# Layer-0 attention: maxima in half tiles on alternating banks, PV four tiles behind, every second tile multiplied in plain fp32

**Profile.** How to read it: one execution, slowest core, us unless ns; L and a number is a source line. 1 busy time by engine, 2 the same in 40 slices (tenths; PEclk the granted TensorE clock), 3 DMA queues, 4 the chain that set the end, 5 groups by cost and what they waited for, 6 DMA issues and landing times.

```text
span 3995.2 us, 49904 instructions
## 1 busy us (share of the span) xinstructions
PE 3621.0 (91%) x16896; PEld 2836.7 (71%) x16896; DVE 1988.8 (50%) x2296; ACT 1831.2 (46%) x2551; POOL 1176.7 (29%) x571
## 2 busy tenths in 40 slices
PE   8777799999999999999887777999999999999998
PEld 7544477777777787787675444777777777877876
DVE  5555432155555456455555554321555554554555
ACT  3566642255345355354235666422553453553542
POOL 5555664200200200201255556642002002002012
PEclk9888899999999999999998888999999999999999
DMA  5111033500200201100251110335002002011002
GB/s 173 29 30 30 13 106 109 176 22 22 80 22 16 85 19 46 59 27 22 73 173 29 30 30 13 106 111 174 22 22 80 22 16 85 21 46 56 27 22 74
DMA packets 190931, 231.72 MB, mean 58 GB/s; under 512 B 23697, under 2 KB 132241, under 8 KB 190673
## 3 DMA queue, kind: packets, MB, share of 16 engines
q1 hardware_dynamic: 190672, 228.36, 18.3%
HBM read 181.64 MB, written 33.82 MB: 54 GB/s over the span
## 4 chain that ended last, share of the span: by engine, by line
issue 72%; POOL 25%; PE 2%; SPq 0%; POOLq 0%; DVE 0%; DMA 0%; ACT 0%; DVEq 0%
POOL pl L1264 10%; POOL gl L1264 8%; POOL qwl L1264 4%; POOL cl L1264 1%; PE ps L634 1%; PE ps L636 1%; PE ps L635 1%; POOL x L1347 0%; POOL act L1321 0%; SPq L450 0%; DMA graw<-in_wq_dram 0%; PE ps L701 0%; POOL rstd L1278 0%; POOLq L1267 0%; POOL vw L1295 0%
## 5 line engine op out<-in xcount | busy, mean ns | idle before, releaser
L1027 ACT ACTIVATE ph<-ps 128x512 fp32r<-128x512 f32 x768 | 457.6, 599 | 808.5 <-PE ps L773 808.5
L1397 DVE TENSOR_TENSOR pl<-ps,ph 128x512 fp32r<-128x512 f32 (+1 forms) x832 | 599.8, 728 | 395.4 <-ACT ph L1027 393.5
L1264 POOL TENSOR_TENSOR gl<-graw,gh 128x1024 fp32r<-128x1024 f32 (+1 forms) x204 | 422.4, 2071 | 1177.0 <-ACT gh L1027 1177.0
L1611 DVE TENSOR_REDUCE nmax<-ps 128x1 f32<-128x1536 f32 x256 | 450.0, 1758 | 383.9 <-PE ps L636 383.9
L1264 POOL TENSOR_TENSOR pl<-e,ph 128x1024 fp32r<-128x1024 f32 x192 | 455.3, 2378 | 313.4 <-ACT ph L1106 313.2
L1264 POOL TENSOR_TENSOR qwl<-qraw,qwh 128x1024 fp32r<-128x1024 f32 x64 | 152.5, 2383 | 1271.3 <-ACT qwh L1027 1271.3
L1027 ACT ACTIVATE gh<-graw 128x1024 fp32r<-128x1024 f32 (+1 forms) x204 | 188.5, 924 | 673.1 <-PE ps L636 631.8
L773 PE MATMUL ps<-ident,e 128*128 128x128 f32 x3072 | 456.9, 272 | 6.2 <-ACT e L1193 6.2
L773 PEld LDWEIGHTS ps<-ident,e 128*128 128x128 f32 x3072 | 379.7, 140 | 109.3 <-ACT e L1193 11.6
L1193 ACT ACTIVATE e<-ps,nmax 128x1536 f32<-128x1536 f32 x256 | 394.2, 1540 | 90.0 <-DVE nmax L1611 90.0
L1472 DVE TENSOR_REDUCE nm<-ps 128x1 f32<-128x1024 f32 x256 | 313.0, 1223 | 210.4 <-PE ps L727 209.5
(11 more groups left out here) (176 smaller groups left out, 6776.3 us busy)
## 6 DMA issues: line engine op xcount, KB each, us to landing
graw<-in_wo_dram SPq DMA_DIRECT2D x80, 512.0 KB, 3.4
qraw<-in_wq_dram SPq DMA_DIRECT2D x64, 512.0 KB, 4.1
craw<-in_ctxT_dram SPq DMA_DIRECT2D x32, 512.0 KB, 3.6
graw<-in_w_kv_dram SPq DMA_DIRECT2D x48, 256.0 KB, 2.7
graw<-in_wq_dram SPq DMA_DIRECT2D x16, 512.0 KB, 4.6
qp<-qh SPq DMA_DIRECT2D x128, 64.0 KB, 2.0
graw<-in_wbase_dram SPq DMA_DIRECT2D x16, 512.0 KB, 3.4
graw<-in_w_kv_dram SPq DMA_DIRECT2D x16, 512.0 KB, 4.0
```

What stands on the lines that cost most here:

```text
L1027: return sc.activation(o, i, ACT.Copy, scale=scale)
L1264: return po.tensor_tensor(o, i, h.bitcast(F32), ALU.subtract)
L1397: return v.tensor_tensor(o, i, h.bitcast(F32), ALU.subtract)
L1611: v.tensor_reduce(nmax[:, j % 2, t:t + 1], ps[:, s_bank(j, t):s_bank(j, t) + 3, :].rearrange("p a n -> p (a n)"), X, ALU.max, negate=True) ...
```

**Timings so far.**

| what | us |
|---|---|
| median of three | 3997.94 |
| the profiled execution | 3997.01 |
| its span, first to last instruction | 3995.2 |
| PE busy (matmul), share | 3621.0, 91% |
| DVE busy, share | 1988.8, 50% |
| ACT busy, share | 1831.2, 46% |
| GpSimd (POOL) busy, share | 1176.7, 29% |

**Computes.**

```
x = layernorm(x); x = rmsnorm(x) * ln_w           # 512 queries
q = (x @ wq.T).reshape(..., 32 heads, 32)         # 32 query heads
k, v = ctx @ wk.T, ctx @ wv.T                     # 8 key/value heads, 1024 keys
scores = q @ k / sqrt(32)                         # 4 query heads share a key head
out = softmax(scores, float32) @ v
x = x + out @ wo.T
```

**Patch.**

- Maxima: each tile of 512 + 512 keys becomes two items of 512 columns with a product and a reduce of their own, into `half0`. With the turn a group has 33 items (`NI0`), and items alternate between banks 0 and 1 through all groups. An item waits for the reduce of the item two before. `join_max0` reduces the halves to `nm0` in SBUF.
- Their places: `ahead0` gives each tile two items (one ahead of the scores, one behind), the turn comes at tile 10, and tiles 10 to 15 already take the first 12 items of the group after next. The q projection takes one item per chunk of groups 2 to 7: those of group 0, its turn, and the first 12 of group 1 (`early0`).
- `pack_max` uses two DMAs; SP's order is written anew (`next_q` and where sums and inverses go).
- Tiles with odd u are not split: one exponential into `ex` in fp32, no low part, and for each chunk one product in plain fp32 with `vx`, which has the sum of V's high and low parts in its first 32 columns, zeros in the next 64, and ones in the last. DVE's `lo0` is gone.
- Rings: `ph0` and `pl0` of 3 tiles, `e0` of 2, `ex` of 3; PV four tiles behind.

```diff
-LAG0, LAG1 = 3, 2
+LAG0, LAG1 = 4, 2
+RP0, RE0, RX0 = 3, 2, 3
+NI0 = 2 * GT + 1
...
+        half0 = sb("half0", [P, TT, R0, 2], F32)
...
-            ph0 = sb("ph0", [P, UT, 2 * T], F32R, part)
-            pl0 = sb("pl0", [P, UT, 2 * T], F32R, part)
+            ph0 = sb("ph0", [P, RP0, 2 * T], F32R, part)
+            pl0 = sb("pl0", [P, RP0, 2 * T], F32R, part)
+            e0 = sb("e0", [P, RE0, 2 * T], F32, part)
...
-                e0 = sb("e0", [P, UT - 1, 2 * T], F32, inner)
-                nmh = sb("nmh", [R0, T], F32R, inner)
-                nml = sb("nml", [R0, T], F32R, inner)
+                vx = sb("vx", [P, 2, UT, VW + 1], F32, inner)
+                ex = sb("ex", [P, RX0, 2 * T], F32, inner)
...
+        def item0(b, g, k):
+            return b * (KV0 * NI0) + (g * NI0 + k)
+        def item_bank(g, k):
+            return SB0 + (g * NI0 + k) % 2
+        def split0(g, j, u):
+            return (g * R0 + j) * 2 + u // 2
+        def ahead0(g, i):
+            if i < 10:
+                q, first, second, third = g + 1, [2 * i + 12], [2 * i + 13], []
+            elif i == 10:
+                return [], [(g + 1, 2 * GT)], [(g + 2, 0)] if g + 2 < KV0 else []
+            else:
+                q = g + 2
+                first, second, third = [([], [1], [2]), ([3], [4], [5]), ([6], [7], []), ([8], [9], []), ([10], [11], [])][i - 11]
+            return [[(q, k) for k in ks] if q < KV0 else [] for ks in (first, second, third)]
+        def early0(n):
+            if n < 2 * GT:
+                return [(0, n)]
+            if n == 2 * GT + 1:
+                return [(0, 2 * GT)]
+            if n == 2 * GT + 3:
+                return [(1, 0)]
+            return [(1, n - 2 * GT - 4)] if n > 2 * GT + 4 else []
...
                 def pack_max(g):
-                    wait(nm_lo, b * KV0 + g + 1)
-                    for j in range(R0):
-                        for r, row in ((0, nmh), (1, nml)):
-                            sp.dma_start(qp[NK0 + r:NK0 + r + 1, g % 2, j, :].bitcast(F32), row[j:j + 1, :].bitcast(F32)).then_inc(m_packed[g % 2], 16)
+                    wait(mx0_done, item0(b, g, 2 * GT) + (4 if g + 1 < KV0 else 3))
+                    for r, row in ((0, nmh), (1, nml)):
+                        sp.dma_start(qp[NK0 + r:NK0 + r + 1, g % 2, :, :].bitcast(F32), row.bitcast(F32)).then_inc(m_packed[g % 2], 16)
...
+                def next_q(g, j):
+                    if g + 2 < KV0:
+                        wait(st_ready, tile0(b, g, j, UT - 1) + 1)
+                        pack_q(g + 2, j)
                 for g in range(KV0):
                     more, later = g + 1 < KV0, g + 2 < KV0
+                    if g > 0:
+                        next_q(g - 1, 3)
                     if later:
                         if g > 0:
                             wait(st_ready, tile0(b, g, 0, 0))
                         pack_k(g + 2)
                     if g > 0:
+                        store_sum(g - 1, 2)
+                    next_q(g, 0)
+                    if g > 0:
                         store_sum(g - 1, 3)
                         load_sums(g - 1)
-                    for j in range(R0):
-                        if later:
-                            wait(st_ready, tile0(b, g, j, UT - 1) + 1)
-                            pack_q(g + 2, j)
-                        if j == 2 and g == KV0 - 1:
-                            load_g(G_WO0 + 2, rows(wo0, 2))
-                            load_g(G_WO0 + 3, rows(wo0, 3))
-                        if j == 1 and g > 0:
-                            store_inverses(g - 1)
-                            load_inverses(g - 1)
-                        if j == 2 and more:
-                            store_sum(g, 1)
-                            pack_max(g + 1)
-                            store_sum(g, 2)
-                        elif j in (0, 1, 2) and (j != 1 or not more):
-                            store_sum(g, j)
+                    next_q(g, 1)
+                    if g > 0:
+                        store_inverses(g - 1)
+                        load_inverses(g - 1)
+                    store_sum(g, 0)
+                    if more:
+                        pack_max(g + 1)
+                    else:
+                        load_g(G_WO0 + 2, rows(wo0, 2))
+                        load_g(G_WO0 + 3, rows(wo0, 3))
+                    next_q(g, 2)
+                    store_sum(g, 1)
+                store_sum(KV0 - 1, 2)
                 store_sum(KV0 - 1, 3)
                 load_sums(KV0 - 1)
                 store_inverses(KV0 - 1)
...
-                def max_scores0(g, i):
-                    j, t = i // TT, i % TT
-                    if t == 0:
+                def max_scores0(g, k):
+                    j, t, half = k // (2 * TT), k // 2 % TT, k % 2
+                    if t == 0 and half == 0:
                         pe.wait_ge(q_packed[g % 2][j], b * (KV0 // 2 * 48) + (g // 2 + 1) * 48)
                         if j == 0:
                             pe.wait_ge(k_packed[g % 2], b * (KV0 // 2 * 48) + (g // 2 + 1) * 48)
                             if g == 0:
                                 wait_acc(A_Q0 + 2)
-                            else:
-                                pe.wait_ge(nm_lo, b * KV0 + g)
-                    pe.wait_ge(mx0_done, b * NT0 + (g * GT + i + 1))
-                    for half in range(2):
-                        mm = pe.matmul(ps[:, SB0 + half, :], qp[0:NK0, g % 2, j, t * P:(t + 1) * P],
-                                       kp[0:NK0, g % 3, half * 512:(half + 1) * 512], start=True, stop=True)
-                    mm.then_inc(s0_ready, 1)
+                    pe.wait_ge(mx0_done, item0(b, g, k) + (2 if k == 1 and g > 0 else 1))
+                    pe.matmul(ps[:, item_bank(g, k), :], qp[0:NK0, g % 2, j, t * P:(t + 1) * P],
+                              kp[0:NK0, g % 3, half * 512:(half + 1) * 512], start=True, stop=True).then_inc(s0_ready, 1)
                 def turn_max0(g):
-                    pe.wait_ge(mx0_done, b * NT0 + (g * GT + GT + 1))
+                    pe.wait_ge(mx0_done, item0(b, g, 2 * GT) + 1)
+                    pe.wait_ge(nm_found, b * KV0 + g + 1)
                     for t in range(TT):
-                        tr = pe.transpose(ps[0:R0, SB0, t * P:(t + 1) * P], nm0[:, t, :], ident[:, :])
+                        tr = pe.transpose(ps[0:R0, item_bank(g, 2 * GT), t * P:(t + 1) * P], nm0[:, t, :], ident[:, :])
                     tr.then_inc(nm_turned, 1)
+                def stream0(items):
+                    for g, k in items:
+                        if k < 2 * GT:
+                            max_scores0(g, k)
+                        else:
+                            turn_max0(g)
                 for g in range(KV0):
                         mm = mm3(ps[:, g, :], gh[:, g % 2, w], gl[:, g % 2, w], xh[:, c, :], xl[:, c, :], c == 0, c == DC - 1)
                         if c == DC - 1:
                             mm.then_inc(g_used, 1)
-                        if 2 <= g < 6 and c % 2 == 1:
-                            max_scores0(0, (g - 2) * 4 + c // 2)
-                    if g == 5:
-                        turn_max0(0)
+                        if g >= 2:
+                            stream0(early0((g - 2) * DC + c))
...
                         if j == 0:
                             pe.wait_ge(vw_ready, b * KV0 + g + 1)
-                    if u < UT - 1:
-                        pe.wait_ge(lo0_pool, pool0(b, g, j, u) + (NACC + 1))
+                    o, n = ps[0:VW, OB0[j % 2], :], split0(g, j, u)
+                    if u % 2 == 0:
+                        pe.wait_ge(lo0_pool, pool0(b, n))
                     else:
-                        pe.wait_ge(lo0_dve, head0(b, g, j) + (H0 + 2))
+                        pe.wait_ge(exp0_done, tile0(b, g, j, u) + (GT + 3))
                     for i in range(2):
                         c, m = 2 * u + i, slice(i * T, (i + 1) * T)
-                        pe.matmul(ps[0:VW, OB0[j % 2], :], vw[:, g % 2, c, 0:VW], ph0[:, u, m], start=c == 0, stop=False)
-                        mm = pe.matmul(ps[0:VW, OB0[j % 2], :], vw[:, g % 2, c, 0:VW], pl0[:, u, m], start=False, stop=c == C0 - 1)
+                        if u % 2 == 0:
+                            pe.matmul(o, vw[:, g % 2, c, 0:VW], ph0[:, n % RP0, m], start=c == 0, stop=False)
+                            mm = pe.matmul(o, vw[:, g % 2, c, 0:VW], pl0[:, n % RP0, m], start=False, stop=False)
+                        else:
+                            mm = pe.matmul(o, vx[:, g % 2, u - 1 + i, 0:VW], ex[:, n % RX0, m], start=False, stop=c == C0 - 1)
                     mm.then_inc(pv0_done, 1)
                 pe.wait_ge(vw_ready, b * KV0 + 1)
                 pending = []
                 for g in range(KV0):
-                    more = g + 1 < KV0
                     for i in range(GT):
-                        if more and i < 12:
-                            max_scores0(g + 1, turned0(i))
```

(71 more changed lines are left out.)

47 lines of the change are left out of this document (15 added, 32 removed).

**Outcome.** Faster: a run takes 4.8% less time than it did.

Before and after were measured against each other on one chip, four runs each. Before has a median of 3998.03 us (3994.35 to 4006.7), the changed kernel 3805.66 us (3804.65 to 3810.12): a ratio of 0.9518, 95% interval 0.9501 to 0.9535, 192.4 us less. The forecast was 3837 in a range of 3775 to 3912, so the direction and most of the size came as worked out, and 32 us more were saved than the sum had.

A forecast was written before the change was run, and what follows sets the result against it. A chain of waits, chiefly the maxima's product-and-reduce rounds, bound layer-0 attention groups. Savings of 10.3 (first group), 58.2 (groups 1 to 6) and 11.4 (last), 79.9 us per batch element, 160 for two, gave 3997 - 160 = 3837 us, range 3775 to 3912.

The forecast's parts named there:

- the two waits of the earlier trace rows: TensorE's waits in a layer-0 attention group: for the maxima's reduce (6.1 us, 10.2 for weight loads) and packed-maxima DMA (5.2 us).
- the upper bound: Plain fp32 product of 512 columns: 0.95 us, scaled from keys-by-queries products read as eight of 64 columns; 0.92 was taken.
- TensorE's sum of a middle group: Layer-0 attention: 37.2 us of TensorE products and transposes plus 4.3 us of stalls, 41.5 us per group in place of 51.2.
- Group 6: Next-to-last attention group of each batch element, counted like groups 1 to 5: 41.5 us in place of 51.2.
- Groups 0 and 7: First and last attention groups: 42.0 us in place of 52.3 (10.3 saved), and 30.4 in place of 41.8 (11.4 saved).
- Packing: Copies of packed maxima before a group's scores: two DMAs and an earlier turn remove the 5.2 us wait, with 6 us reserve.
- The stall that I costed in detail: At head ends, a max product waits for the reduce behind DVE's fold: 0.5 us with restart, three times a group, 1.5.
- no stalls: Rival: attention groups take only TensorE's 37.4 us, 3778 us in total; chance 0.10.
- maxima still pacing: Rival: slower half reduces or a join behind GpSimd make groups 5 us longer, 46.5 us, 3907 in total; chance 0.09.
- packing late: Rival: SP, held by loading the inverses, issues the maxima's copies late; 5.2 us per group return, 3910 us; chance 0.05.
- two passes: Rival: plain fp32 products take two passes' time, TensorE 29.8 us a group and ACT next, 3736 us in total; chance 0.04.
- The clock's rival: Plain products don't hold TensorE's clock at 2.4 GHz; below 0.79 mean, attention gets slower, 4280 us in total; chance 0.04.

**Why the forecast was right, and where it missed.**

**What bound the kernel before**: the runs bear out the chain of maxima. With all halves in one bank the groups are back at 52.4 us and more (4023 us); with the plain products in the kernel before, and so `lo0` out of its chain, they fall by 0.8 to 3.3 us with more work on TensorE (3952 us); and halves, copies and order together, without plain products, are worth 141 us. But "neither scores, exponentials nor PV set it" was too strong, and the two waits of the earlier trace rows were not the whole of it: the chain contains products, and they take longer where the granted clock is lower. With the late wait cut to 1.69 us the same group took 48.2 us at 0.89 and 54.6 at 0.78. The step read the clock in the earlier trace rows and gave it no term.

**Half reduces and the join**: 0.687 and 0.19 us, forecast 0.69 and 0.2. DVE 25.07 for 25.9, ACT 26.04 for 27.5, GpSimd 21.36 for 21.5.

**Plain product**: the term 0.92 measured 0.86, and the upper bound was derived wrongly. Every plain product is two MATMULs in the trace, and the program issues four products where the earlier trace rows shows eight, so these were four of 64 columns, 0.24 apart; scaled by columns they would give 1.9 for 512, not 0.95. The fixed part is larger than I took it for, and 0.86 fell near my value by luck of two errors. The Trainium skill ("FP8 and Floating Point Precision", TensorE Precision Notes) has true fp32 in four passes; the trace, at 0.86 / 0.23 = 3.7 fp32r products, comes close to it.

**TensorE's sum of a middle group**: 96 x 0.23 + 16 x 0.86 + 0.4 = 36.2 for 37.2, and stalls of 40.3 - 36.2 = 4.1 for 4.3. The group came out 1.2 us under 41.5; ten of them are 12 us of the 32. That TensorE becomes the bound and the clock goes to 1.00 was right (fp32r products in their place: 3682 us).

**Group 6** was counted as "groups 1 to 6: 6 x (51.2 - 41.5)". But the first 12 halves of a group's maxima are now found one group earlier, so group 6, which has no group after next, loses 12 products and the turned bank's stalls: 34.7, not 41.5. Two elements: 13.6 us, the largest single miss.

**Groups 0 and 7**: PV four tiles behind leaves 12 PV tiles to group 0 and 20 to group 7. Group 7 is then 32 x 0.23 + 10 x 0.92 + 10 x 1.72 = 33.8 (measured 33.9 up to the output projection, forecast 30.4), and group 0 took 37.6 and 36.4, forecast 42.0. Against the savings of the forecast, 10.3 and 11.4, that is +10.0 and -6.8 us over both elements. With the 4.1 us outside attention the 32 us are accounted for: 12 + 13.6 + 10.0 - 6.8 + 4.1 = 32.9. Four of the five terms miss to the same side.

**Packing**: the wait is gone and the reserve is real, and larger than the 6 us forecast (eight copies: same time).

**PV four tiles behind**: I checked only that it was enough for the exponential and the difference, and gave it no cost. It costs 24 us: three behind was enough as well, and four puts the long last product of a head ahead of ACT's copy. The stall that I costed in detail, 1.5 us a group at the folds, was that price; I followed it and didn't ask what it would be with the old distance.

**What the plain products are for**: the sum had them only as a cost on TensorE. Without them the kernel is slower, by 51 us and by 75 at the same PV distance. The reading that fits the rows is that the other three engines, with 29.7 to 33.4 us each, can't keep TensorE fed; it waits for them 6.7 us a group.

**The rivals**: the total, 3806 us, lies as near to "no stalls" (3778) as to the forecast (3837), so the groups' rows decide. No stalls is refuted by a group of 40.3 us and not 37.4; maxima still pacing (3907) by waits on reduces of 0.3 us; packing late (3910) by no wait on DMA; two passes (3736) by 0.86 us a product. The clock's rival (4280) wanted a mean under 0.79 here; it was 1.00. But the reason given against it does not hold: with two copies in the kernel before no gap of over 5 us was left on TensorE in these groups, and the clock was 0.78. Nor do plain products keep it full everywhere: group 0 took 37.6 us at 0.91, 36.4 at 0.95, and 38.9 at 0.87 with eight copies.

**What to carry to other kernels.**

When a group's time is the sum of a chain, find the resource that closes it (here one pair of banks, filled by every step) and let two halves of it alternate; then sum the engine that comes next. Count each stage of a software pipeline with the work that its own neighbours leave to it, the first and last two above all, and when a consumer is moved further behind, ask which copy its last product now delays: a distance beyond what is needed isn't free. Where the granted clock is below full beside idle gaps, a term that removes a wait, or work, can't be priced alone: measure it, and read it group by group beside the clock, in every repetition of the stage, and not from the total. The same shorter wait stood here in groups of 48.2 and of 54.6 us, and more work on TensorE with less on the others was faster.

**What was not expected of the hardware.**

- A plain fp32 product of 512 columns is two MATMULs 0.43 us apart, 0.86 us together at full clock, against 0.23 for fp32r; one of 64 columns takes 0.24.
- The granted clock differs between groups of one execution with the same instructions, and the same waits of TensorE's products to 0.1 us: 43.91 us at 0.92 and 40.95 at 1.00.
- With one wait cut from 5.2 us to 1.7, the clock of the stretch was 0.78 in the first batch element, where it had been 0.87, and between 0.81 and 0.93 in the second; with the score products doubled on top, between 0.85 and 0.97. Why, and why the level of a stretch stays where it is, is open.
- Two kernels that differ from the one before in this attention alone lost 32 and 29 us outside it, 20 of the 32 in six idle stretches of TensorE of 2.8 to 4.2 us that no wait accounts for.
- The join, a reduce from SBUF to SBUF, took 0.19 us in all 16 places, 14 of them under a GpSimd operation and two with GpSimd idle. `al`, with two SBUF sources, takes 0.69 us in the changed kernel with GpSimd idle and about 2.5 in most of its places beside a GpSimd operation; it averages 2.19 before.
